# A fused attention and expert kernel: another order of loads, clears and first steps

### What does this kernel compute?

```python
x = x + xattn0(_layernorm(x), ctx_1024, ctx_1024, mask, Wq, bq, Wk, bk, Wv, bv, Wo, bo)   # 16 heads of 8
x = x + ffn0(_layernorm(x), Wg, W1, b1, Wo, bo)                # 8 experts of 256, top 2
x = x + xattn1(_layernorm(x), ctx_1024, gamma, beta, w_q, w_kv, w_out, b_out, gate)       # 16 heads of 64
x = x + ffn1(_layernorm(x), router_w, gate_w, up_w, down_w, shared_gate_w, shared_up_w, shared_down_w)

# xattn0:
scores = jnp.einsum('bhqd,bhkd->bhqk', q, k) / jnp.sqrt(jnp.float32(HD))
scores = jnp.where(mask, jnp.float32(-1000000000000000.0), scores)
attn = jax.nn.softmax(scores, axis=-1)
ctx = jnp.einsum('bhqk,bhkd->bhqd', attn, v)
```

### What was edited?

- The pattern `vpat`, its load and the VectorE copy of it are gone. `vbd` is cleared to zero (tiles 0 and 1 by VectorE, 2 to 7 by GpSimd), the value rows are laid out with 9 columns per head, preset to one, and the 12 transfers carry the one with the values.
- GpSimd clears `pair_o` instead of VectorE, and `p` is cleared in its padding alone.
- The loads are issued in another order, from other queues, some in two parts, and none waits for the pattern.
- TensorE runs 4 products of zeros (128x256) before its first real one.
- `kbd` is made in three pieces per tile, one for each group of heads, with a wait for each.
- The planned times of all streams, in all four stages, are new, so the order of work on each engine may differ everywhere.

```diff
     "act.step_a": (
-        (15.86, 27.69, 38.50, 46.00, 57.94, 68.29, 81.28, 92.70,),
+        (19.05, 22.43, 31.45, 42.42, 49.41, 58.75, 70.35, 86.31,),
...
     "pe.step_d": (
-        (232.53, 236.16, 241.92, 248.06, 254.21, 260.36, 266.50, 270.68,),
+        (222.81, 226.18, 232.32, 238.00, 243.44, 249.58, 255.35, 259.53,),
...
-        v_rows = sb("v_rows", [KP, B, D])
+        v_rows = sb("v_rows", [KP, B, H, OW])
...
-        vpat_s = sb("vpat_s", [128, PC // 2, HH * OW])
...
+        WARM, VBD_DVE = 4, 2
...
             def loads():
                 yield
-                srcs = {"ctx": (ctx_s[:, :], ctx_t), "w0": (w0_s[:, :, :], w0), "hmask": (hmask_s[:, :], hmask),
-                        "bv": (bv_s[:, :], bv.broadcast_to([KP, D]))}
+                srcs = {"ctx": (ctx_s[:, :], ctx_t), "w0a": (w0_s[:, 0:2, :], w0[:, 0:2, :]), "hmask": (hmask_s[:, :], hmask),
+                        "w0b": (w0_s[:, 2:4, :], w0[:, 2:4, :]), "wq": (wq_s[:, :], wq), "wk": (wk_s[:, :, :], wk),
+                        "x1": (xr[:, 2:B, :], x[:, 2:B, :]), "wout": (wout_s[:, :, :], wout), "wv": (wv_s[:, :, :], wv),
+                        "gate": (gate_s[:, :], gate.broadcast_to([128, 1])),
+                        "rows": (rows_s[:, :, :], rows.unsqueeze(0).broadcast_to([128, 3, D])),
+                        "wg": (wg_s[:, :], wgt_in), "wgl": (wgl_s[:, :], wglast.broadcast_to([128, E0]))}
                 for n, (dst, src) in srcs.items():
                     sp.dma_start(dst, src).then_inc(load[n], 16)
-                loaded(sp, "vpat")
-                srcs = {"wq": (wq_s[:, :], wq), "wk": (wk_s[:, :, :], wk)}
-                for n, (dst, src) in srcs.items():
-                    sp.dma_start(dst, src).then_inc(load[n], 16)
 
             def values():
                 yield
                 sp.wait_ge(v_done, 2)
-                sp.wait_ge(vbd_init, 1)
+                sp.wait_ge(vbd_init, 2)
                 for c in range(PC // 2):
                     for h, key, row, n in segments(c):
-                        src = v_rows[key:key + n, :, :].rearrange("k t (a d) -> k (t a) d", a=2)
-                        sp.dma_start(vbd[row:row + n, :, :, c, h * OW:h * OW + HD].rearrange("p t a d -> p (t a) d"),
-                                     src[:, :, h * HD:(h + 1) * HD]).then_inc(v_diag, 16)
+                        src = v_rows[key:key + n, :, :, :].rearrange("k t (a h) o -> k (t a) h o", a=2)
+                        sp.dma_start(vbd[row:row + n, :, :, c, h * OW:(h + 1) * OW].rearrange("p t a o -> p (t a) o"),
+                                     src[:, :, h, :]).then_inc(v_diag, 16)
 
             def more_loads():
                 yield
-                srcs = {"wout": (wout_s[:, :, :], wout), "wv": (wv_s[:, :, :], wv), "wg": (wg_s[:, :], wgt_in),
-                        "wgl": (wgl_s[:, :], wglast.broadcast_to([128, E0])),
-                        "gate": (gate_s[:, :], gate.broadcast_to([128, 1]))}
-                for n, (dst, src) in srcs.items():
-                    sp.dma_start(dst, src).then_inc(load[n], 16)
+                sp.dma_start(wo0_s[:, :, :], wo0).then_inc(load["wo0"], 16)
 
...
+                ps.memset(vbd[:, VBD_DVE:B, :, :, :], 0.0).then_inc(vbd_init, 1)
+                ps.memset(pair_o[:, :, :, :], 0.0).then_inc(bd_zero, 1)
...
                 if t == 0:
                     loaded(pool, "hmask")
-                    pool.wait_ge(k_done, 2)
+                pool.wait_ge(k_done, t // 4 + 1)
                 wait(pool, a_scores, (t - 1) * 3)
-                ps.tensor_tensor(kbd[:, t % 2, :].rearrange("p (h k) -> p h k", h=H),
-                                 k_t[:, t * KP:t * KP + K].unsqueeze(1).broadcast_to([128, H, K]),
-                                 hmask_s[:, :].unsqueeze(2).broadcast_to([128, H, K]), ALU.mult).then_inc(a_kbd, 1)
+                for h0, h1 in GROUPS:
+                    ps.tensor_tensor(kbd[:, t % 2, h0 * K:h1 * K].rearrange("p (h k) -> p h k", k=K),
+                                     k_t[:, t * KP:t * KP + K].unsqueeze(1).broadcast_to([128, h1 - h0, K]),
+                                     hmask_s[:, h0:h1].unsqueeze(2).broadcast_to([128, h1 - h0, K]),
+                                     ALU.mult).then_inc(a_kbd, 1)
...
-                srcs = {"x0": (xr[:, 0:2, :], x[:, 0:2, :]), "ident": (id_s[:, :, :], ident), "cols": (cols_s[:, :], cols),
-                        "vpat": (vpat_s[:, :], vpat), "mask": (mask_s[:, :, :], mask), "x1": (xr[:, 2:B, :], x[:, 2:B, :]),
-                        "rows": (rows_s[:, :, :], rows.unsqueeze(0).broadcast_to([128, 3, D])),
-                        "wo0": (wo0_s[:, :, :], wo0)}
+                srcs = {"x0": (xr[:, 0:2, :], x[:, 0:2, :]), "cols": (cols_s[:, :], cols), "eye": (id_s[:, 0, :], ident[:, 0, :]),
+                        "mask": (mask_s[:, :, :], mask), "bv": (bv_s[:, :], bv.broadcast_to([KP, D])),
+                        "less": (id_s[:, 1, :], ident[:, 1, :])}
                 for n, (dst, src) in srcs.items():
                     act.dma_start(dst, src).then_inc(load[n], 16)
...
-                for buf in (pair_q, pair_o):
-                    ve.memset(buf[:, :, :, :], 0.0).then_inc(bd_zero, 1)
-                ve.memset(p[:, :, :, :], 0.0).then_inc(p_zero, 1)
+                ve.memset(pt[:, 0, 0:2, :], 0.0).then_inc(warm_zero, 1)
+                ve.memset(v_rows[:, :, :, :], 1.0).then_inc(v_ones, 1)
+                ve.memset(pair_q[:, :, :, :], 0.0).then_inc(bdq_zero, 1)
+                ve.memset(vbd[:, 0:VBD_DVE, :, :, :], 0.0).then_inc(vbd_init, 1)
+                ve.memset(p[:, :, :, K:KP], 0.0).then_inc(p_zero, 1)
+                link(ve.memset(mark[:, :], BIG))
+                link(ve.memset(lg[:, :], BIG))
                 yield
                 first_stats(0, 0, 2)
-                yield
-                loaded(dve, "vpat")
-                ve.tensor_copy(vbd[:, :, :, :, :].rearrange("p t a c o -> p (t a) (c o)"),
-                               vpat_s[:, :, :].rearrange("p c o -> p (c o)").unsqueeze(1)
-                               .broadcast_to([128, 2 * B, PC // 2 * HH * OW])).then_inc(vbd_init, 1)
                 yield
                 first_normed(0, 0, 2)
                 yield
                     yield
                     loaded(dve, "bv")
                     dve.wait_ge(v_ready, i + 1)
-                    ve.tensor_tensor(v_rows[:, 4 * i:4 * i + 4, :],
-                                     bank[4 + i][0:KP, :].rearrange("p (t d) -> p t d", d=D),
-                                     bv_s[:, :].unsqueeze(1).broadcast_to([KP, 4, D]), ALU.add).then_inc(v_done, 1)
-                yield
-                first_stats(1, 2, B)
-                loaded(dve, "cols", "ident")
+                    if i == 0:
+                        dve.wait_ge(v_ones, 1)
+                    ve.tensor_tensor(v_rows[:, 4 * i:4 * i + 4, :, 0:HD],
+                                     bank[4 + i][0:KP, :].rearrange("p (t h d) -> p t h d", h=H, d=HD),
+                                     bv_s[:, :].rearrange("p (h d) -> p h d", d=HD).unsqueeze(1)
+                                     .broadcast_to([KP, 4, H, HD]), ALU.add).then_inc(v_done, 1)
+                yield
+                loaded(dve, "cols", "less")
                 link(ve.tensor_scalar(tt[:, :], id_s[:, 1, :], cols_s[:, 2:3], None, ALU.mult))
                 ve.tensor_copy(tt[:, D - 1:D], cols_s[:, 3:4]).then_inc(tt_done, 1)
                 yield
+                first_stats(1, 2, B)
+                yield
                 first_normed(1, 2, B)
-                yield
-                link(ve.memset(mark[:, :], BIG))
-                link(ve.memset(lg[:, :], BIG))
...
                 yield
-                loaded(pe, "ctx", "w0")
+                pe.wait_ge(warm_zero, 1)
+                zeros = pt[:, 0, 0:2, :].rearrange("p c q -> p (c q)")
+                for i in range(WARM):
+                    te.matmul(bank[FILL][:, 0:256], zeros[:, 0:128], zeros, start=True, stop=True)
+                yield
+                loaded(pe, "ctx", "w0a")
...
                 for g in range(3):
                     yield
+                    pe.wait_ge(a_kbd, 3 * t + g + 1)
                     if g == 0:
-                        pe.wait_ge(a_kbd, t + 1)
```

More of the change, by code:

```diff
@@ L48 @@
     "act.context_high": (
-        (8.08,),
+        (4.06,),
     ),
     "act.experts": (
[8 rows of a table removed]
[8 rows of a table added]
     ),
     "act.experts_in": (
-        (37.59, 39.26, 47.46, 50.83, 56.50, 63.64, 69.22, 74.27,),
+        (32.38, 33.99, 40.03, 41.86, 48.86, 49.97, 57.54, 61.40,),
     ),
     "act.fill": (
-        (16.25, 17.29, 21.56, 23.00, 24.83, 26.66, 28.08, 32.21, 32.73, 36.24, 38.91, 40.77, 44.27, 45.46, 47.11,
-         48.85, 50.49, 54.51, 56.16, 57.60, 59.07, 60.21, 62.06, 66.58, 67.73, 69.78, 71.17, 73.55, 77.22, 80.03,
-         84.09, 86.59, 90.12, 92.18, 95.42, 97.39,),
```

(149 more changed lines are left out.)

### What does the profiler show before the change?

The page is one execution under the profiler, slowest core; times in us unless marked ns, Lnnn a source line. Parts: engine busy times, 40 slices in busy tenths (PEclk is TensorE's granted clock), DMA queues, the critical chain, the costliest instruction groups (busy, mean ns, idle before and its releaser), DMA issues.

```text
span 287.5 us, 4971 instructions
## 1 busy us (share of the span) xinstructions
PE 262.9 (91%) x1558; PEld 214.1 (74%) x1558; DVE 213.9 (74%) x657; ACT 155.6 (54%) x396; POOL 147.8 (51%) x147
## 2 busy tenths in 40 slices
PE   2549699999999999989999999699989999999995
PEld 1426478988887778777788887367766898998994
DVE  7985676766666666768777877989999988767770
ACT  3115776446563455366677776564545746355541
POOL 0742931768654010567678779364445646333431
PEclk9957999999999999999999999999999999999999
DMA  7935300532165776920000000003442400000000
GB/s 221 341 78 37 71 3 1 148 105 64 52 146 145 181 190 156 365 58 0 1 2 0 3 1 0 0 2 105 125 138 63 117 5 1 13 17 9 11 11 21
DMA packets 38027, 21.64 MB, mean 75 GB/s; under 512 B 12320, under 2 KB 34800, under 8 KB 37872
## 3 DMA queue, kind: packets, MB, share of 16 engines
q1 hardware_dynamic: 36848, 20.06, 26.0%
q10 hardware_dynamic: 1152, 1.25, 1.3%
HBM read 15.21 MB, written 5.77 MB: 73 GB/s over the span
## 4 chain that ended last, share of the span: by engine, by line
PE 81%; issue 6%; DVE 5%; ACT 4%; POOL 2%; POOLq 0%; ACTq 0%; DVEq 0%
PE bank L1343 11%; PE bank L1345 11%; PE bank L1344 11%; PE bank L1563 7%; PE bank L1456 6%; PE bank L1429 6%; PE bank L1626 5%; PE bank L1534 5%; PE bank L1445 3%; PE bank L1549 3%; PE bank L1579 2%; PE bank L1507 2%; PE bank L1400 2%; PE bank L1430 1%; POOL scale L688 1%
## 5 line engine op out<-in xcount | busy, mean ns | idle before, releaser
L1214 DVE SCALAR_TENSOR_TENSOR ub<-th,bank 128x256 f32<-128x256 f32 x64 | 26.1, 414 | 9.7 <-ACT th L917 8.8
L1091 DVE TENSOR_REDUCE mx<-bank 128x6 f32<-128x462 f32 (+1 forms) x48 | 27.6, 578 | 6.8 <-PE bank L1430 5.2
L917 ACT ACTIVATE th<-bank 128x256 f32<-128x256 f32 x64 | 24.0, 381 | 10.4 <-PE bank L1345 9.8
L772 POOL TENSOR_TENSOR inter<-z,comb 128x512 f32<-128x512 f32 x16 | 16.7, 1045 | 25.1 <-DVE comb L1321 15.7
L1343 PE MATMUL bank<-w_hi,lhs_hi 128*128 128x512 f32 x64 | 27.4, 427 | 1.5 <-DVE ub L1214 1.0
L680 POOL TENSOR_TENSOR scale<-var,root 128x1 f32<-128x1 f32 x24 | 13.3, 556 | 29.9 <-DVE var L1105 29.9
L1345 PE MATMUL bank<-w_hi,lhs_lo 128*128 128x512 f32 x64 | 25.2, 395 | 0.0
L1344 PE MATMUL bank<-w_lo,lhs_hi 128*128 128x512 f32 x64 | 25.2, 394 | 0.0
L719 POOL TENSOR_TENSOR kbd<-k_t,hmask_s 128x1232 f32<-128x1232 f32 x8 | 18.1, 2269 | 11.1 <-PE bank L1430 11.1
L1429 PE MATMUL bank<-kbd,q_t 128*128 128x462 f32 (+1 forms) x48 | 22.0, 540 | 0.6 <-issue 0.6
L1534 PE MATMUL bank<-b_all,xn_t 128*128 128x462 f32 (+1 forms) x48 | 18.8, 517 | 3.2 <-DVE p L1243 3.2
(11 more groups left out here) (180 smaller groups left out, 754.0 us busy)
## 6 DMA issues: line engine op xcount, KB each, us to landing
vw<-vw_scratch SPq DMA_DIRECT2D x8, 640.0 KB, 4.5
vw_scratch<-vws SPq DMA_DIRECT2D x8, 320.0 KB, 3.1
w_s<-w1t_in SPq DMA_DIRECT2D x8, 256.0 KB, 3.1
w_last<-w1last_in SPq DMA_DIRECT2D x8, 256.0 KB, 3.8
vw_scratch<-vws SPq DMA_DIRECT2D x4, 256.0 KB, 3.6
wide_s<-gu_in SPq DMA_DIRECT2D x1, 1024.0 KB, 6.0
vw_scratch<-vws SPq DMA_DIRECT2D x4, 192.0 KB, 3.1
down_s<-down_in SPq DMA_DIRECT2D x1, 576.0 KB, 8.6
```

The costliest lines, as they stand in the source:

```text
L917: ac.activation(th[:, e % 4, :], bank[e % 4][:, F0:2 * F0], ACT.Tanh, scale=0.5).then_inc(b_tanh, 1)
L1091: ve.tensor_reduce(mx[:, t % 2, h0:h1], src[:, 0:(h1 - h0) * K].rearrange("p (h k) -> p h k", k=K), AX.X, ALU.max).then_inc(done, 1)
L1214: ve.scalar_tensor_tensor(out=ub[:, e, :], in0=th[:, e % 4, :], scalar=1.0, in1=bank[e % 4][:, 0:F0], op0=ALU.add, op1=ALU.mult).then_inc( ...
```

### How fast was the old version?

| | before |
|---|---|
| time, median of 3 (lowest to highest) | 289.29 us (288.87 to 289.42) |
| time of the profiled execution | 289.29 us |
| span of the profile | 287.5 us |
| TensorE products (PE) busy | 262.9 us (91%) |
| VectorE (DVE) busy | 213.9 us (74%) |
| ScalarE (ACT) busy | 155.6 us (54%) |
| GpSimd (POOL) busy | 147.8 us (51%) |
| chain of waits that ended last: share of PE | 81% |

### Faster or slower?

Faster: a run takes 3.2% less time than it did.

| | before | after |
|---|---|---|
| time, median (lowest to highest) | 289.32 us (288.87 to 289.42) | 279.85 us (279.66 to 280.49) |
| time of the profiled execution | 289.29 us | 279.66 us |
| span of the profile | 287.5 us | 277.9 us |
| PE busy | 262.9 us (91%) | 263.1 us (95%), 3.78 of it products of zeros |
| DVE / ACT / POOL busy | 213.9 / 155.6 / 147.8 us | 212.8 / 156.7 / 151.7 us |

Both times are medians of four runs. The ratio is 0.9679, 95% interval 0.9661 to 0.9698: 9.5 us less.

A forecast was written before the change was run, and what follows sets the result against it. TensorE was taken to bound the kernel, busy 262.9 of 287.5 us. Gains of 3 + 2.5 + 2.5 = 8 us, less 0.5, gave 289.3 - 7.5 = 281.8 us, 8 times in 10 between 277.0 and 286.5.

The forecast's parts named there:

- the chain: Beginning, through scale, normalization and transpose of the first two tiles, until 16.93 us: two stretched pieces, forecast to give 5.5 us.
- the clock: TensorE's 9 us at 0.50 to 0.55 clock after its wait: shorter gap and dummy products give back 2.5 us.
- The copy of the pattern: Beginning: GpSimd's 3.55 us scale ends only just after VectorE's 3.15 us copy into vbd; dropping the copy saves 3 us.
- kbd in three pieces: Beginning: two normalizations take 4.50 us beside GpSimd's 4.49 us kbd; VectorE gets in between shorter pieces, saving 2.5 us.
- The clears moved to GpSimd: Beginning: clears leave VectorE, but GpSimd clears most of vbd and pair_o ahead of the scale; nothing more counted.
- ScalarE and the loads: Beginning: ScalarE's copies and the loads must keep up earlier, costing 0.5 us.
- The new order: Later stages: moves the same products, so no term, but a width of about 3 us to each side.

### Why was the prediction right?

The forecast was 281.8 us (277.0 to 286.5), and the kernel took 279.85 us. The main cause was the one it named. In the beginning, TensorE's first work on x waited on a chain of VectorE and GpSimd that the two engines stretched for each other. With the beginning alone new and the order of all later work as before, the kernel took 280.44 us, and with the new order behind the old beginning 290.62 us. The first transpose of x starts at 9.87 us in place of 16.93. With the beginning alone new, this lead of 7.06 us was carried and grew to 9.1 us by 28 us. TensorE's idle time of the first 35 us fell from 14.8 to 5.3 us, and that of all the rest stayed (9.9 and 9.5 us). The single terms were less exact than the sum: the chain gave 7.06 us where 5.5 were forecast, and the clock 1.6 us or less where 2.5 were. These two errors partly cancel, and this much of the hit is luck.

**The copy of the pattern, put at 3 us.** The forecast was that the scale on GpSimd, which took 3.55 us beside VectorE's copy of 3.15 us, would lose some 3 us with the copy. Right in the chain: the scale fell to 0.71 us, by 2.84 us. At the end it was less. With the pattern, its load and its copy put back into the changed kernel in place of the clears, the first transpose came 3.43 us later, and the kernel took 282.15 us, 2.3 us more. The rest was absorbed: at the first copy into `b_all` the delay was 4.2 us, and at the start of stage C 2.2. In that kernel VectorE also waited 2.70 us for the load of the pattern, which it did not before, so the 2.3 us are no clean price of the copy.

**kbd in three pieces, put at 2.5 us.** The forecast was that VectorE's two first normalizations, 4.50 us beside GpSimd's `kbd`, would get in between shorter pieces. Right in mechanism, too small. They fell to 1.64 us, 0.82 us each beside pieces of 0.88 us on average. With `kbd` in one piece per tile the first transpose came 2.86 us later and the kernel took 283.29 us, 3.4 us more. One normalization took 2.29 us beside a whole piece of 2.27 us, but 0.34 us alone: its length follows that of GpSimd's instruction, as if it were blocked until that one ends. The Trainium skill, "SBUF — State Buffer", section "Who interferes with whom", states this as an exclusive lock of a port pair that VectorE and GpSimd share, held for a whole instruction, and counts `tensor_scalar` and `copy` of VectorE among those that may take it. The trace agrees: 2.29 against 2.27 us here, and the scale of 3.55 us beside the copy of 3.15 us before.

**The clears moved to GpSimd, counted at nothing.** The forecast expected GpSimd's clears to hold the scale and cancel what VectorE saved. This term was missed. VectorE's list ahead of the first statistics got shorter, so the variance was ready at 7.26 us in place of 8.62, 1.36 us earlier. These lines are from the kernel before:

```profile
5.61 2.19 DVE L1032 MEMSET p<- 128x2560 f32 x1 [0.48 <-issue]
...
8.45 0.17 DVE L1020 TENSOR_SCALAR var<-ag 128x2 f32<-128x2 f32 x1
```

And these from the kernel after:

```profile
1.02 3.69 POOL L685 MEMSET vbd<- 128x4320 f32 x1
...
4.66 1.79 POOL L686 MEMSET pair_o<- 128x2048 f32 x1
...
5.94 0.14 DVE L1037 MEMSET p<- 128x96 f32 x1
```

GpSimd's own clears (3.69 and 1.79 us) ended at 6.45 us, before it was needed. The chain's 7.06 us are these 1.36, the 2.84 of the scale and the 2.86 of the normalizations; the prediction had 5.5. The 1.36 us are read from the two traces, not tested alone.

**The clock, put at 2.5 us.** The forecast was that a shorter gap and dummy products would give back most of a stretch at low clock. This is the step that was worst argued. Before, the granted clock was 0.50 to 0.55 from 15 to 25 us, the lower of the two levels (1.2 of 2.4 GHz), after TensorE had idled 5.8 us. After, it was 0.71 from 10 to 15 us and 0.95 from 15 to 20 us, so the transposes and the queries now came ahead of the low stretch and the last products behind it. In the kernel with the beginning alone new, the lead grew by only 1.6 us between the transposes and the products of `pair_q` at 19 us, through that stretch. The same three groups of products, first in the kernel before and then with the beginning alone new, account for 1.4 us of it:

```profile
16.93 0.66 PE L1368 MATMUL bank<-id_s,xh 128*128 128x128 f32 x2 [5.82 <-DVE xh L1025]
18.07 1.22 PE L1372 MATMUL bank<-xn_t,w_s 128*128 128x256 f32 x2 [0.47 <-ACT xn_t L821]
...
23.24 2.56 PE L1388 MATMUL bank<-tt,wq_s 128*128 128x128 f32 x16
```

```profile
9.87 0.41 PE L1368 MATMUL bank<-id_s,xh 128*128 128x128 f32 x2 [1.77 <-DVE xh L1020]
10.75 0.70 PE L1372 MATMUL bank<-xn_t,w_s 128*128 128x256 f32 x2 [0.47 <-ACT xn_t L816]
...
15.20 1.95 PE L1388 MATMUL bank<-tt,wq_s 128*128 128x128 f32 x16
```

The dummy products had no part in this gain. Without them the granted clock was 1.00 in every window of the first 35 us and the work was 0.90 us ahead at 16 to 28 us. They quicken the products of keys and values (3.46 us in place of 6.1), which were not waited for, and so open a gap of 1.75 us ahead of the transposes; from the first scores at 12.06 us on the clock is low. Where that gap was longer, 4.25 us with `kbd` in one piece and 4.84 us with the pattern put back, the clock was low already at the transposes (0.66 us for the two in place of 0.41). That the gap brings it down is read from these traces, not tested alone.

Single executions show what the low clock is worth at the end. Of 20 executions of the kernel before, the 14 with a mean granted clock of 0.981 or 0.982 took 288.64 to 289.38 us, and the 6 with 0.970 or 0.976 took 289.90 to 290.33. In the changed kernel the one execution at 1.000 took 279.88 us, no less than the two at 0.994 (279.66 and 279.82 us): what is left of the low stretch costs nothing there that shows.

Leaving the dummies out still cost 2.3 us (282.13 us), and not by the clock. By the trace of that kernel, GpSimd's work in the new order is tied to the transfers of expert weights, and 0.7 us of delay there put a normalization beside a GpSimd instruction (1.42 us in place of 0.34). With the order of before the same omission made no difference that shows (280.75 against 280.44 us). What stays open is why SyncE's issue of one transfer took 1.48 us in place of 0.43 in the one run that was profiled; all four runs without dummies were slower (281.13 to 283.50 us) than all with them (279.66 to 280.49), so the loss itself was not one unlucky run.

**ScalarE and the loads, put at 0.5 us lost.** Not tested by itself. ScalarE was busy for 156.7 us (155.6 before), and TensorE was never seen to wait for it for more than 1.0 us in the first 35 us. Nor was the new order of the loads tested alone. In the first 20 us of the changed kernel only the products of keys and values are seen to wait for a load, by 0.6 us, and they are off the chain.

**The new order, no term.** Right: 279.85 us for the whole change against 280.44 us with the beginning alone new, with ratios whose intervals overlap. The order moved waits. TensorE idled 1.5 us of the 60 us from 120 to 180 us before and 3.2 after, but 4.5 and 0.8 us of the 50 that follow.

### What carries over to other kernels?

Where two engines' instructions show the same length over the same stretch (4.50 beside 4.49 us), suspect that one blocks the other; cut the long one into pieces, let the critical one fall between them, and test it, as 4.50 us fell to 1.64 here. In a kernel whose busiest engine has hardly a gap later on, much of what is taken from the first chain arrives at the end, so start there: here a delay of 3.43 us at the first transpose became 2.3 us, and one of 2.86 us became 3.4. Dummy products are to be judged by the run without them and by where the clock falls afterwards: here the granted clock fell on the chain with them and never without them, and their worth of 2.3 us did not show in another order of the later work.

### What did the runs show of the hardware?

The granted clock does not tell all of TensorE's speed. The first real products ran under a granted clock of 1.00 both without the dummy products ahead of them and with them. First the kernel without dummies, then the changed one:

```profile
4.75 2.47 PE L1359 MATMUL bank<-ctx_s,w_s 128*128 128x320 f32 x4 [4.75 <-DMA w_s<-w_in]
...
7.01 3.62 PE L1364 MATMUL bank<-w_s,ctx_s 128*80 128x128 f32 x16
```

```profile
4.82 1.55 PE L1359 MATMUL bank<-ctx_s,w_s 128*128 128x320 f32 x4
...
6.21 1.91 PE L1364 MATMUL bank<-w_s,ctx_s 128*80 128x128 f32 x16
```

The same 16 products take 3.62 us or 1.91 us, nearly a factor of two, and both windows say 1.00. So in the first microseconds of this kernel the length of the products is the better witness. The Trainium skill, "TensorE: Matmul & The Clock Gate", section "Seeing it yourself", warns that the clock events of a trace have been seen to be unreliable on trn2; this case agrees with it by the two numbers above.

VectorE's clears did not suffer beside GpSimd's: clearing `pair_q` took 1.76 us both alone, before, and beside GpSimd's 3.69 us clear of `vbd`, after. Besides the copy and the normalizations, the conversion of the mask met GpSimd: it took 1.25 us beside the pieces of `kbd` in the changed kernel, and 0.47 us before, when `kbd` had just ended.
